# A ViT layer with a routed FFN: the loads of the fourth expert's weight units placed behind the residual's and the x rows' stores

**Profiler page.** One profiled execution on the slowest core, in us unless ns is written; L12 is line 12 of the kernel. 1 busy time (PEld: TensorE's weight loads), 2 busy tenths in 40 slices (PEclk: granted clock), 3 DMA queues, 4 the chain that ended last, 5 costly groups with the idle time before them and its releaser, 6 DMA issues.

```text
span 368.8 us, 7092 instructions
## 1 busy us (share of the span) xinstructions
PE 275.5 (75%) x2334; PEld 208.2 (56%) x2334; DVE 231.2 (63%) x535; ACT 172.5 (47%) x269; POOL 184.2 (50%) x151
## 2 busy tenths in 40 slices
PE   0529758989999972120028999999999999999970
PEld 0429437875556551120015777887887887887850
DVE  4999995067999858993036987445445445445430
ACT  4959942553604775200006885444444444444420
POOL 3888887731012243000230866667667667666531
PEclk9975567999999995555558999999999999999995
DMA  4992552805051403007965832323243232241200
GB/s 122 321 294 96 180 177 62 302 6 149 1 144 31 126 2 86 1 0 239 304 171 171 217 48 27 46 43 52 39 55 49 35 53 45 35 58 23 26 7 0
DMA packets 22815, 35.46 MB, mean 96 GB/s; under 512 B 5350, under 2 KB 16092, under 8 KB 22782
## 3 DMA queue, kind: packets, MB, share of 16 engines
q1 hardware_dynamic: 13406, 26.77, 24.1%
q0 software_dynamic: 9088, 7.65, 13.9%
q10 hardware_dynamic: 288, 0.59, 0.5%
HBM read 29.40 MB, written 7.16 MB: 99 GB/s over the span
## 4 chain that ended last, share of the span: by engine, by line
PE 57%; POOL 15%; DVE 9%; DMA 7%; issue 6%; SPq 2%; ACT 1%; POOLq 0%; DVEq 0%
PE ps L1571 18%; POOL sroom L587 11%; PE ps L1586 11%; PE ps L1594 7%; PE ps L1494 6%; PE ps L1581 5%; PE ps L1453 4%; POOL sroom L583 3%; DMA sroom<-x_rows,idx 2%; DMA x_rows<-sroom 2%; PE ps L1563 2%; DMA id_sb<-id 1%; DVE sroom L1241 1%; DVE wroom L1072 1%; SPq L554 1%
## 5 line engine op out<-in xcount | busy, mean ns | idle before, releaser
L627 POOL DMA_INDIRECT out<-sroom,idx x40 | 64.3, 1607 | 59.7 <-DVE sroom L1282 41.1
L1571 PE MATMUL ps<-wroom,sroom 128*128 x400 | 73.2, 331 | 4.3 <-issue 4.3
L618 POOL DMA_INDIRECT sroom<-x_rows,idx x40 | 44.2, 1105 | 52.0 <-DMA x_rows<-sroom 40.1
L866 ACT ACTIVATE sroom<-ps,wsc 128x768 f32<-128x768 f32 x40 | 36.1, 901 | 71.6 <-PE ps L1571 71.6
L1289 DVE SCALAR_TENSOR_TENSOR sroom<-ps,wsc,sroom 128x768 f16<-128x768 f32 x40 | 40.7, 1017 | 38.8 <-ACT sroom L870 38.8
L870 ACT ACTIVATE sroom<-ps,wsc 128x768 f16<-128x768 f32 x40 | 36.0, 901 | 49.9 <-PE ps L1594 49.9
L1571 PEld LDWEIGHTS ps<-wroom,sroom 128*128 128x128 f16 x400 | 38.9, 99 | 28.0 <-issue 7.5
L587 POOL DMA_INDIRECT sroom<-px,id_sb x32 | 42.1, 1316 | 9.7 <-issue 9.7
L1586 PE MATMUL ps<-wroom,sroom 128*128 x480 | 46.5, 247 | 0.1
L1586 PEld LDWEIGHTS ps<-wroom,sroom 128*128 128x128 f16 x480 | 37.4, 98 | 3.2 <-issue 0.5
L1282 DVE TENSOR_SCALAR sroom<-ps,gate 128x192 f32<-128x192 f32 x40 | 16.7, 417 | 30.7 <-PE ps L1586 29.3
(11 more groups left out here) (272 smaller groups left out, 461.1 us busy)
## 6 DMA issues: line engine op xcount, KB each, us to landing
stage<-w_fc SPq DMA_DIRECT2D x5, 512.0 KB, 7.2
stage<-w_proj SPq DMA_DIRECT2D x5, 512.0 KB, 5.2
stage<-w_proj SPq DMA_DIRECT2D x4, 576.0 KB, 4.9
uroom<-w_fc SPq DMA_DIRECT2D x4, 512.0 KB, 8.5
uroom<-w_proj SPq DMA_DIRECT2D x4, 512.0 KB, 4.2
x_rows<-sroom SPq DMA_DIRECT2D x2, 800.0 KB
sroom<-w_fc SPq DMA_DIRECT2D x4, 384.0 KB, 3.7
sroom<-w_fc SPq DMA_DIRECT2D x8, 192.0 KB, 4.2
```

Of the source, the lines that this page charges most:

```text
L618: nc.gpsimd.indirect_dma_start(xs[:, r, :], None, x_rows, bass.IndirectOffsetOnAxis(ap=idx[:, i:i + 1].bitcast(U32), axis=0), bounds_check ...
L627: nc.gpsimd.indirect_dma_start(out_rows, bass.IndirectOffsetOnAxis(ap=idx[:, i:i + 1].bitcast(U32), axis=0), o_sb[:, i % O_RING, :], None, ...
L866: nc.scalar.activation(hs[:, par].rearrange("p (k n) -> p k n", k=2), ps[:, 0:2, 0:H // 2], ACT.Gelu_apprx_tanh, scale=fc_back).then_inc(h ...
L1571: ins = mm(ps[:, half, 0:H // 2], lhsT=x3[:, par, x * P:(x + 1) * P], rhs=fc16[:, bass.ds(e * H + (w * N_FC + half * (H // 2)), H // 2)], ...
```

**Old kernel.**

| what | value |
|---|---|
| median of 3 runs | 372.07 us (370.63 to 372.10) |
| the profiled execution's own time | 370.56 us |
| its span in the trace | 368.8 us |
| busy share: TensorE matmul / VectorE / GpSimd / ScalarE | 75% / 63% / 50% / 47% |
| mean granted TensorE clock | 0.863 |
| stretch from 164 to 190 us: TensorE busy, DMA share, bytes moved | 0.12 us, 0.86, 249 GB/s |
| stretch from 190 to 195 us: TensorE busy, granted clock | 3.52 us, 0.50 |
| stretch from 230 to 360 us: TensorE busy, DMA share, bytes moved | 127.12 us, 0.29, 40 GB/s |

**Computes.**

```python
router_probs = softmax(x @ w_gate)               # x: 192 wide, 8 experts
top_p, top_i = top_k(router_probs, 2)
top_p = top_p / sum(top_p)
h = gelu(x @ w_fc[expert])                       # 192 -> 768, for the 2 picked experts
o = h @ w_proj[expert]                           # 768 -> 192
out = residual + sum over the 2 picks of top_p * o
```

**Modification.** SyncE's loads of the units 9, 10 and 11 (expert 3) stood before the stores of the residual and of the x rows. The loads of units 9 and 10 now stand behind the residual's stores, and that of unit 11 behind the x rows' stores. The waits of each load (the room must be free: unit 9 waits until unit 3 has been split, unit 10 for unit 4, unit 11 for unit 5) are the same.

```diff
-            def unit_loads_of(e):
+            def unit_loads_of(e, kinds=range(3)):
 
                 at = e * H
-                for n in range(3 * e, 3 * e + 3):
+                for n in [3 * e + kind for kind in kinds]:
                     before = [m for m in range(e) if UNIT_ROOM[m] == UNIT_ROOM[e]]
                     if before:
                         sp.wait_ge(piece_low, 3 * before[-1] + n % 3 + 1)
...
             unit_loads_of(2)
-            unit_loads_of(3)
 
             sp.wait_ge(h2_ready, B)
             sp.wait_ge(h2last_ready, 1)
             for lt in range(2):
                 sp.dma_start(out[:, P * lt:P * lt + P, :].rearrange("b l d -> l b d"), h[:, lt]).then_inc(base_out, 16)
             sp.dma_start(out[:, NT, :], h_last[:, :]).then_inc(base_out, 16)
+            unit_loads_of(3, (0, 1))
             rows = x_rows.rearrange("(b l) w -> l b w", b=B)
             sp.wait_ge(gates_ready, 1)
             sp.wait_ge(xlow_ready, B // 2 + 1)
             for lt in range(2):
                 sp.dma_start(rows[P * lt:P * lt + P], xr[:, B * lt:B * lt + B, :]).then_inc(x_out, 16)
             sp.dma_start(rows[NT], xr[0:B, 2 * B, :]).then_inc(x_out, 16)
+            unit_loads_of(3, (2,))
             sp.wait_ge(base_out, 48)
             sp.sem_inc(landed, 1)
             for e in range(4, NE):
                 unit_loads_of(e)
```

**Outcome.** Change in run time: -5.7%.

| what | before | after |
|---|---|---|
| median | 371.37 us (4 runs, 370.63 to 372.10) | 350.49 us (4 runs, 349.80 to 350.68) |
| ratio to before, 95% interval | | 0.9434 [0.9406, 0.9463] |
| the profiled execution's own time | 370.56 us | 350.41 us |
| its span in the trace | 368.8 us | 348.6 us |
| mean granted TensorE clock | 0.863 | 0.884 |

What follows compares the result with a forecast made beforehand. The first block was to be bound by the indices and VectorE's low parts, the 40 blocks behind by TensorE, their length kept. Sum: 372.1 - 20.5 (earlier first block) + 1.5 (late units) = 353 us, range 350 to 357.5.

Steps and rivals of the forecast that it cites:

- The path: Before the first block: x rows' stores issue from 149.4 us, land near 159; the gather then waits only for the indices.
- The gather's start: First gather, bound by the indices: starts at about 165.1 us, not 182.0, taking 16.9 us off the path.
- Its landing: First gather's landing on emptier DMA engines: the median 2.7 us instead of 7.75, which would give 168 us.
- The start of the first block: Block 0, after VectorE's low parts of units 6 and 7 (169.1): near 169.6 us against 190.4, about 20.5 us less.
- What is given back: Beside block 0: units 11 and 12 land close to first use and may hold ScalarE, about 1.5 us lost.
- The base: Time of the kernel before from which the sum starts: 372.1 us.
- The way to a slower kernel: First seven blocks: units from 11 on arrive over 3 us late at each, about 374 us; slower had chance 0.02.

**Why the prediction was right.**

The forecast was 353 us (350 to 357.5) with 0.96 for faster; measured were 350.49 us, 20.9 us less than before. The path was right; the time lies only 0.5 us above the low end of the range.

**The main cause.** TensorE stood still from 165 to 190 us in the kernel before, because of the order of SyncE's queue. The stores of the normalized rows, which every gather waits for, had their data at 149 us, but stood in SyncE's program behind the load of weight unit 11, and that load waited until 167.25 us for VectorE to free its buffer. This is shown by a run, not only argued: with SyncE's order left as it was and only the wait made short (VectorE works out that one low part ahead of the routing) the kernel took 350.58 us (0.9459 of the kernel before, timed beside it) against the changed kernel's 350.49 (0.9434), and the intervals of the two ratios overlap. It was a wait of the issuing engine, and not the order of the bytes on the DMA engines.

**The gather's start: right.** I predicted that the first gather would go out at about 165.1 us, bound by the indices, not at 182.0. It went out at 165.17.

**Its landing: right.** I predicted 2.7 us on an emptier DMA queue in place of 7.75. TensorE began to turn the rows 2.9 us after the issue (165.17 and 168.05).

**The start of the first block: 1.3 us too little.** I put the gain at 20.5 us; the rows of block 0 and its up projection came 21.8 us earlier. VectorE's low parts of units 6 and 7 were, as predicted, what its copy of the turned rows came behind (they end at 168.67 and the copy starts at 168.59, the two overlapping a little); but they were hardly the later of the two, for TensorE had turned the rows at 168.53. I had set the copy's start near 169.6, half a microsecond after those low parts (169.1), compared with 190.40 before, and rounded the difference of 20.8 down; it was 168.59, with nothing between. In the profiled execution 0.4 us of it were gained ahead of the indices, where the change does nothing; that is drift between executions.

**What is given back: right in size by luck, wrong in cause.** I gave back 1.5 us of the gain because the weight units from 11 on would land close to their use and hold ScalarE. ScalarE, which works out the high parts, did not wait for them in the changed kernel (its trace has no idle time ahead of any of the high parts): its high part of unit 11 begins at 174.22, as the GELU of block 0 ends, and that of unit 12 at 176.76, as its next copy ends. 1.5 us were indeed lost, in block 1's up projection, 3.26 us instead of 1.80, at a granted clock of 0.50 instead of 1.00. With 11 unused matmuls on TensorE ahead of the first block the clock was at 1.00 in time, that projection took 1.80 us, and the span went from 348.6 to 347.3 us. What failed is that step: the sum had no term for the clock. I took it for granted that in both kernels only the first up projection would run at 0.50, and the loss that I did price, ScalarE held by late units, did not come at all.

**The base.** The sum started from 372.07 us; with one more run the median before is 371.37. The terms above give 371.4 - 21.8 + 1.5 = 351.1 us, 0.6 over what was measured. With the base, the miss of 2.5 us is 0.7 of base, 1.3 of the first block, and about 0.5 that no row accounts for.

**The two stores apart.** With only the x rows' stores ahead of the load of unit 11 the kernel took 354.36 us, 16.5 less than the kernel before timed beside it (370.84); with only the residual's stores ahead 365.29 us, 5.6 less. The x rows carry most of it, and the two single gains add up to 22.0, 1.1 more than both together bring, which is within the scatter of the kernel before (370.01 to 371.79). What waits for the residual's stores to land is only the weight loads from unit 12 on and the scatters. Late, they fall into the stretch after 167 us. Ahead of the x rows they held back the first gather by 4.0 us (issued at 181.99, against 178.00 without them). Whether that is their 1.5 MB on the DMA engines (busy for 0.86 of the time from 164 to 190 us before the change) or the 4.2 us in which SyncE issues them (167.68 to 171.89) was not told apart. With the residual's stores behind the x rows' there were 1.8 us more in two register reads of TensorE's sequencer ahead of block 0, and 1.3 us in which TensorE waited for a later block's rows.

**The way to a slower kernel** that I named, late weight units in the first seven blocks, didn't come. From block 1 to the end the changed kernel keeps its lead of 20.0 to 20.3 us. In the kernel that stores the residual behind unit 11 those units did come later (expert 4's first load out at 177.20 instead of 167.31); there ScalarE waited 2.4 us for them in all, and no more than 4.1 us were lost in the span.

**What to carry to other kernels.**

A DMA queue is a program: look in the issuing engine's timeline for long stretches without an issue, find the wait of the instruction that ends them, and ask which of the DMAs behind it had their data already. The profile shows such a wait as nothing at all, an issue of 0.33 us; what gives it away is a store that goes out 23 us after the instruction that wrote its data. There are two cures, moving the ready DMA ahead of the blocked one and making the blocking wait end early. Here the times don't tell them apart (350.49 and 350.58 us), but the second put its work ahead of the indices on VectorE and made them 1.5 us later. So take the one that costs no buffer and no critical engine anything.

**What the runs showed that I had not expected.**

- **When the clock comes back differs from kernel to kernel.** TensorE ran block 0's up projection at about half speed in all the kernels (3.2 to 3.4 us, where later blocks need 1.80). In the changed kernel the clock was back at 179 us, 11 us after the transposes of the first block's rows at 168.05; in the kernel before it was at 0.93 from 196 to 198 us, 6 to 8 us after its own at 189.88; and with SyncE's order kept and its wait taken away it was at 0.96 from 175 to 177 us, 5.5 to 7.5 us after its own at 169.53. The Trainium skill ("TensorE: Matmul & The Clock Gate", section "What's actually happening") says that the moment depends on where the first matmul falls and varies between runs of one kernel. It gives half a microsecond either way for it; the three traces here lie further apart, 5.5 to 11 us after the first block's transposes. That it varies between executions of one kernel the record supports in part. It holds the mean granted clock of every execution, and within one kernel it differs: 0.858 in the longest of the seven executions of the kernel before (371.79 us) and 0.872 in the shortest (370.01), 0.884 in the longest with the filler matmuls (349.98 us) and 0.898 in the shortest (348.81). With only the x rows' stores ahead, though, the two don't go together (0.877 at 354.24 us, 0.890 at 354.13). The mean is over the whole span, and of each kernel only one trace was kept, so nothing shows at which block the clock came back in the others. About 1.5 us can thus come or go with the clock alone, and have nothing to do with the waits that a change takes away.
- **GpSimd's gather instruction got longer.** The gathers of the first five blocks took 1.10, 1.00, 1.00, 0.99 and 1.00 us in the kernel before, with VectorE idle, and 1.10, 1.12, 1.55, 1.55 and 1.55 in the changed one, where VectorE works out low parts and weight loads are on the DMA engines at the same time. With only the residual's stores ahead, gathers of 1.00 us met loads at 312 to 369 GB/s but an idle VectorE, so the loads alone don't do it. It cost nothing here, since TensorE waits only for the first one, and what does it was not tried.
